# Two transformer blocks on one core: exponentials issued two by two, keys in the fourth PSUM bank, value products one gate or up product later

### Which function is being tuned?

```python
c_q = _layernorm(x @ W_d_q.T + b_d_q, ...)            # 85 columns
q = (c_q @ W_u_q.T + b_u_q)                           # 16 heads of 16, half of each rotated
kv_n = _layernorm(c_kv[..., :128], ...)
kv = kv_n @ W_u_kv.T + b_u_kv                         # keys (8 a head) and values (16 a head)
scores = jnp.einsum('bhqd,bhkd->bhqk', q_full, k_full) * scale
probs = jax.nn.softmax(jnp.where(causal, scores, -jnp.inf), axis=-1)
y = jnp.einsum('bhqk,bhkd->bhqd', probs, v)           # then y @ W_o.T + b_o
...
inter = gelu(x @ Wg.T) * (x @ Wu.T)                   # 2048 wide, weights dequantized from 4 bits
out = inter @ Wd.T
```

### What was edited?

On ScalarE two exponentials are issued, then the copies of fills that are ready; the second part of `b1`'s keys (`k_second`) goes behind the first four exponentials, and its third part (`k_third`, VectorE) likewise. Keys are computed in `ring[3]`, with waits to suit; values wait for the query remainder in place of the key remainder. `values(., 2)` stands behind the next gate product and `values(., 3)` behind the next up product. `latents(b1 + 1)` goes ahead of `turn_y(b1)`. VectorE makes the last high part ahead of `normalize(., 1)`, and makes high parts by a reduction of one element in place of a copy.

```diff
 def back(c):
+                if c >= 4 and c % 4 == 0:
+                    pe.wait_ge(s_kr, 4 * (c // 4) - 2)
 def up_k(nb):
-                pe.wait_ge(s_qr, 2 * nb + 2)
+                if nb % 2:
+                    pe.wait_ge(s_mT, nb)
-                    o = ring[2][:, m * SEQ:(m + 1) * SEQ]
+                    o = ring[3][:, m * SEQ:(m + 1) * SEQ]
 def up_v(nb):
-                pe.wait_ge(s_kr, 2 * nb + 2)
+                pe.wait_ge(s_qr, 2 * nb + 2)
 def turn_max(nb):
+                if nb % 2 == 0:
+                    pe.wait_ge(s_kr, 2 * nb + 2)
 def values(nb, hg):     (hg == 0)
+                    pe.wait_ge(s_kr, 2 * (nb + 2 - nb % 2))
 TensorE, b0 (b1 alike with gate1(15), up1(15)):
                 down1(7)
+                gate1(9)
                 values(b0, 2)
-                gate1(9)
+                up1(9)
                 values(b0, 3)
-                up1(9)
 TensorE, end of b1:
                 down1(14)
-                turn_y(b1)
                 if g < G - 1:
                     normed(G + g + 1)
                     pe.wait_ge(s_act, T0 * G + (g + 1) * T1)
                     latents(b1 + 1)
+                turn_y(b1)
                 down1(15)
 ScalarE:
                 a.activation(exps(n), ring[f % 2][:, :], ACT.Exp, scale=SCALE).then_inc(s_e, 1)
-                if n % 3 != 1:
+
+            def probs_hi(nb, *fills):
+                for f in fills:
+                    n = 12 * nb + f
                     a.wait_ge(s_e, n + 1)
                     if n >= NP:
                         a.wait_ge(s_y, (n - NP) // 3 + 1)
...
+                def probs_rest(nb):
+                    probs_e(nb, 4, 5)
+                    probs_hi(nb, 5)
+                    probs_e(nb, 6, 7)
+                    probs_hi(nb, 6)
+                    probs_e(nb, 8, 9)
+                    probs_hi(nb, 8, 9)
+                    probs_e(nb, 10, 11)
+                    probs_hi(nb, 11)
...
                 gelu(7)
-                k_second(b1)
...
-                probs_e(b0, 0, 1, 2, 3)
+                probs_e(b0, 0, 1)
+                probs_hi(b0, 0)
+                probs_e(b0, 2, 3)
+                probs_hi(b0, 2)
+                k_second(b1)
+                probs_hi(b0, 3)
                 hi(7)
-                probs_e(b0, *range(4, 12))
+                probs_rest(b0)
 (b1 alike, without k_second; k_first and k_rest read ring[3])
 VectorE:
-                v.tensor_copy(ph[:, n % NP, :], exps(n)).then_inc(s_phd, 1)
+                v.tensor_reduce(ph[:, n % NP, :], exps(n).unsqueeze(2), AX.X, ALU.max).then_inc(s_phd, 1)
...
                 k_rest(b1)
-                k_third(b1)
-
                 bias_v(b1)
...
                 probs_lo(b0, 0)
+                k_third(b1)
                 probs_hi(b0, 1)
...
                 probs_lo(b0, 2)
+                probs_hi(b0, 3)
                 normalize(b0, 1)
-                probs_hi(b0, 3)
                 probs_lo(b0, 3)
 (b1 alike, without k_third)
```

More of the change, by code:

```diff
@@ L1248, in _ @@
                 down1(13)
+                gate1(15)
                 values(b1, 2)
-                gate1(15)
+                up1(15)
                 values(b1, 3)
-                up1(15)
                 down1(14)
-                turn_y(b1)
                 if g < G - 1:
@@ L1486, in k_first @@
                 for m in range(KD):
-                    a.activation(kp[:, 0, m, :], ring[2][:, m * SEQ:(m + 1) * SEQ], ACT.Identity,
+                    a.activation(kp[:, 0, m, :], ring[3][:, m * SEQ:(m + 1) * SEQ], ACT.Identity,
                                  bias=gb[:, C_BK + m:C_BK + m + 1]).then_inc(s_k0, 1)
@@ L1607, in _ @@
                     ln_std(G + g + 1)
-                probs_e(b1, 0, 1, 2, 3)
+                probs_e(b1, 0, 1)
+                probs_hi(b1, 0)
+                probs_e(b1, 2, 3)
+                probs_hi(b1, 2, 3)
                 hi(13)
-                probs_e(b1, *range(4, 12))
+                probs_rest(b1)
                 gelu(14)
@@ L2237, in k_rest @@
                 for m in range(KD):
-                    v.scalar_tensor_tensor(out=kf[:, m, :], in0=ring[2][:, m * SEQ:(m + 1) * SEQ],
+                    v.scalar_tensor_tensor(out=kf[:, m, :], in0=ring[3][:, m * SEQ:(m + 1) * SEQ],
                                            scalar=gb[:, C_BK + m:C_BK + m + 1], in1=kp[:, 0, m, :], op0=ALU.add,
@@ L2400, in _ @@
                 probs_lo(b1, 2)
+                probs_hi(b1, 3)
                 normalize(b1, 1)
-                probs_hi(b1, 3)
                 probs_lo(b1, 3)
```

### What does the profiler show before the change?

One profiled execution on the slowest core, in us unless ns is written; L12 is line 12 of the kernel. 1 busy time (PEld: TensorE's weight loads), 2 busy tenths in 40 slices (PEclk: granted clock), 3 DMA queues, 4 the chain that ended last, 5 costly groups with the idle time before them and its releaser, 6 DMA issues.

```text
span 710.1 us, 12732 instructions
## 1 busy us (share of the span) xinstructions
PE 666.0 (94%) x4396; PEld 530.0 (75%) x4396; DVE 485.9 (68%) x954; ACT 389.6 (55%) x691; POOL 364.1 (51%) x303
## 2 busy tenths in 40 slices
PE   8999999898979899999999999999999999999996
PEld 4777778787968877777777767777767777776774
DVE  6889876467565748583867687485958476568655
ACT  4654433355545644754864482775465395449173
POOL 3334768756655534462746264454547362326463
PEclk9999999999999899999999999999999999999999
DMA  8566746788965667030025021004303000302100
GB/s 305 186 208 219 270 172 222 237 301 250 293 206 185 216 201 235 16 76 2 1 79 129 2 58 35 2 1 127 82 6 87 1 2 31 85 6 57 34 2 30
DMA packets 66802, 82.72 MB, mean 116 GB/s; under 512 B 7090, under 2 KB 50354, under 8 KB 66738
## 3 DMA queue, kind: packets, MB, share of 16 engines
q1 hardware_dynamic: 63156, 73.39, 32.7%
q0 software_dynamic: 3072, 8.39, 3.7%
q10 hardware_dynamic: 512, 0.13, 0.1%
HBM read 40.34 MB, written 28.84 MB: 97 GB/s over the span
## 4 chain that ended last, share of the span: by engine, by line
PE 66%; DVE 12%; ACT 10%; issue 8%; POOL 2%; another core or an unknown queue 1%; ACTq 1%; POOLq 0%; DVEq 0%
PE acc L658 5%; PE acc L660 4%; PE acc L659 4%; PE pm L660 3%; PE pm L658 3%; PE pm L659 3%; PE ring L658 3%; PE ring L660 3%; PE ring L659 3%; PE ring L1025 3%; PE ring L1019 3%; PE pv L658 2%; PE pv L660 2%; PE pv L659 2%; PE ring L1052 2%
## 5 line engine op out<-in xcount | busy, mean ns | idle before, releaser
L1626 POOL TENSOR_TENSOR hl<-hf,hh 128x512 fp32r<-128x512 f32 (+1 forms) x76 | 101.7, 1339 | 207.2 <-ACT hh L1306 207.0
L1306 ACT ACTIVATE hh<-hf 128x512 fp32r<-128x512 f32 (+1 forms) x76 | 47.5, 629 | 79.2 <-DVE hf L2196 60.7
L658 PE MATMUL acc<-hh,wh 128*128 128x512 f32 (+1 forms) x168 | 72.0, 428 | 3.1 <-POOL hl L1626 3.1
L2260 DVE TENSOR_REDUCE mx<-ring 128x2 f32<-128x512 f32 (+1 forms) x96 | 61.6, 684 | 8.1 <-PE ring L1025 8.1
L660 PE MATMUL acc<-hl,wh 128*128 128x512 f32 (+1 forms) x168 | 66.6, 396 | 0.0
L659 PE MATMUL acc<-hh,wl 128*128 128x512 f32 (+1 forms) x168 | 66.3, 394 | 0.0
L2196 DVE TENSOR_TENSOR hf<-hf,pv 128x512 f32<-128x512 f32 x64 | 43.6, 681 | 30.7 <-PE pv L660 27.3
L1779 POOL TENSOR_TENSOR pl<-act,ph 128x512 f16<-128x512 f32 x32 | 42.6, 1333 | 28.8 <-ACT ph L1521 25.9
L1498 ACT ACTIVATE hf<-pm 128x512 f32<-128x512 f32 x56 | 33.3, 595 | 40.2 <-PE pm L660 34.0
L658 PE MATMUL pv<-xh,wh 128*128 128x512 f32 x128 | 54.0, 422 | 0.0
L660 PE MATMUL pv<-xl,wh 128*128 128x512 f32 x128 | 51.2, 400 | 0.0
(11 more groups left out here) (301 smaller groups left out, 2048.6 us busy)
## 6 DMA issues: line engine op xcount, KB each, us to landing
w4s<-w4hl SPq DMA_DIRECT2D x16, 512.0 KB, 4.1
ws<-qs SPq DMA_DIRECT2D x12, 512.0 KB, 5.0
qT<-qp SPq DMA_DIRECT2D x96, 64.0 KB
kT<-kp SPq DMA_DIRECT2D x96, 64.0 KB
xs<-yg SPq DMA_DIRECT2D x2, 2944.0 KB, 12.6
ys<-act SPq DMA_DIRECT2D x22, 256.0 KB
stage<-w SPq DMA_DIRECT2D x8, 608.0 KB, 5.4
xh<-xs SPq DMA_DIRECT2D x12, 256.0 KB
```

Of the source, the lines that this page charges most:

```text
L658: pe.matmul(o, w_hi, x_hi, start=first, stop=False, skip_group_check=True)
L1306: a.activation(h_parts(n)[0][0:rows, :], hf[0:rows, n % 2, :], ACT.Copy).then_inc(s_hh, 1)
L1626: return pool.tensor_tensor(dst, src, hi.bitcast(F32), ALU.subtract)
L2260: v.tensor_reduce(mx[:, i, h0:h0 + nh], ring[j % 2][:, :].rearrange("p (n k) -> p n k", n=nh), AX.X, ALU.max).then_inc(s_mx, 1)
```

### What were the times without the change?

| | before |
|---|---|
| time, median of 3 runs (lowest to highest) | 714.02 us (712.72 to 715.18) |
| time of the profiled execution; its span | 711.93 us; 710.1 us |
| TensorE (PE) busy | 666.0 us, 94% |
| TensorE weight loads (PEld), beside the matmuls | 530.0 us, 75% |
| VectorE (DVE) busy | 485.9 us, 68% |
| ScalarE (ACT) busy | 389.6 us, 55% |
| GpSimd (POOL) busy | 364.1 us, 51% |
| granted TensorE clock | 0.988 of full speed |

### What was expected?

TensorE, busy 94% of the span, was taken as the bound, so only its waits counted. Gross gain 9 us less 6.7 us for the later third value product: 2.3 us faster, 711.7 us, 80% range 707 to 716.5.

### Faster or slower?

The kernel now needs 1.4% more time.

| | before | changed kernel |
|---|---|---|
| median of 10 runs each (lowest to highest) | 714.9 us (709.38 to 717.85) | 724.69 us (720.65 to 729.56) |
| ratio to before, 95% interval | 1 | 1.0141 (1.0107 to 1.0175) |
| span of the profiled execution | 710.1 us | 722.5 us |
| granted TensorE clock over that span | 0.988 | 0.978 |

The account below looks back on a forecast made before the run.

Parts of the forecast that it names:

- The waits that would go: TensorE's waits before transposed scores, value latents' product and keys, 12.8 us in eight batches: gross gain 9 us.
- 9.3 us ahead of the transposed scores: TensorE's wait for ScalarE's exponentials; issuing them two by two was counted to remove 60%, 5.6 us.
- 3.5 us ahead of keys and values: Waits of 1.8 us before the value latents' product and 1.7 us before the keys: nearly all goes.
- The price of the later value product: Third value product delays normalization, next gated tile and its down product: 2.1 us a group, 8.4 in four, 6.7 counted.
- The way to the other side: Longer chain costs 1.4 us in all eight batches, 11.2 us, against 9 gained: about 717 us; slower overall given 0.22.
- the later turn of y: Second batch's output turned later: adds 0.3 us in three groups, within the case for a slower kernel.
- The reduce in place of the cast: VectorE's high parts made by a reduction instead of a cast: priced at nothing.

### Why was the prediction wrong?

I forecast 711.7 us, 2.3 us faster than before: 9 us gained by waits that go, 6.7 us lost by a later value product. The changed kernel took 724.69 us against 714.9, 1.4% slower.

**Which bound, and where the change acts.** I took TensorE, busy 94%, as the bound, and counted only its waits. That was right: VectorE lost 15 us of work and the kernel got slower.

**The waits that would go.** I forecast that of 9.3 us ahead of the transposed scores 5.6 would go, because the other engines were nearly full, and nearly all of 3.5 us ahead of keys and values. In the changed kernel none of these waits is left in the trace, 12.8 us, and 2.3 us of waits ahead of value products that I had not counted went too. Against that came waits that I had not counted either: the first scores waited 3.2 us for the keys' transfer, the next group's latents 3.1 us for the low part of their input. All waits but those ahead of up products fell from 18.6 to 8.6 us, 10.0 us, so the 9 us were about right in size, partly by luck: what I left out on either side nearly cancels. The gain did not reach the end even without the late value product. With the order of gate, value and up products put back, and all else of the change kept, the kernel took 713.66 us, 0.39% below the one before, and its second block 2.7 us less: value and up products together waited 8.8 us where the kernel before had 2.5. TensorE came sooner to a VectorE that was no further on. That VectorE now makes its last high part (0.67 us) ahead of the second normalization may add to this; it was not run alone.

**The price of the later value product: the step that failed.** I saw that the multiplication of the gated tile stands behind the third normalization on VectorE. But I followed it to the wrong end, the down product that needs the tile, and so priced a stall of 6.7 us in all there, since a whole up product and a value product lay between. That stall did not come: waits ahead of down products were 2.2 us before and 1.9 us after. The first to need that multiplication is the up product of the next tile, because there is one bank `pv` for all of them: `up1` waits for `s_h`, which says that VectorE has read the bank. The change put this up product directly behind the third value product. Nothing lay between, and the wait was 1.85 to 2.18 us a batch, 16.9 us in eight. This is the main cause of the measured outcome. The same order alone, on the kernel before, made it 3.4% slower (742.32 us). Putting the order back in the changed kernel made it 0.4% faster than before. And multiplying the tile ahead of the normalization cut the waits to about 1.26 us each and brought the changed kernel back to the time of before (717.6 us, ratio 1.0001). The 1.26 us that stay end with the tile's GELU and VectorE's last low part, which finish within 0.02 us of each other.

**What the rows held.** The trace of before had the answer: tile 8's multiplication ended at 656.24 us and the up product started at 656.32 us, without a wait but with only 0.08 us to spare. The change took away the gate product and a value product from in front of the up product.

**The clock.** I priced no change of it. In four stretches of 17 to 25 us around these waits the granted clock is 0.90 to 0.93, where before it is 1.00: TensorE is at 1.2 GHz in place of 2.4 GHz for part of each. Behind such waits matmuls of 512 columns start about 0.42 us apart in place of 0.23. The second block took 11.1 us longer than before, of which 6.9 us are waits (16.9 new, 10.0 less elsewhere), and the other 4.2 us fit the lower clock. With the tile multiplied ahead of the normalization, the clock stayed at 1.00 in these places and the block was 3.9 us shorter beyond its shorter waits. With the waits filled by matmuls whose sum nobody reads the clock stayed at 1.00 too and the profiled second block was 3.3 us shorter, in spite of 3.0 us more of waits and filling, though the kernel's time, 724.81 us, did not differ beyond its interval. Of twelve executions of the changed kernel, the two at a granted clock of 0.988, that of the kernel before, took 720.65 and 720.94 us, still about 6 us above the median before, and the others (0.975 to 0.981) 724.23 to 729.56 us: the clock is part of the loss, not most of it. The Trainium skill, "TensorE: Matmul & The Clock Gate", section "What's actually happening", says that the gate follows how busy the array has been lately and has two levels, half and full. The trace agrees on the levels (0.50 and 1.00 in windows of 1 us near 667 us). The falls came behind waits, but behind four of eight nearly equal ones; what decides which is open.

**The way to the other side.** For the case that the kernel gets slower I had named the full 1.4 us of the later value product in all eight batches and 0.3 us in three groups for the later turn of y: 717 us. The late turn cost nothing that shows; instead the latents, which now come first, waited 3.1 us. The right part of the change stood as the cost, with 11.2 us where 16.9 us of waits and some 4 us of lower clock were measured, and at the wrong product.

**The reduce in place of the cast**, priced at nothing: VectorE's high parts fell from 0.99 us on average (31.6 us in 32) to 0.68 us (21.8 us), and GpSimd's low parts from 85.0 to 80.6 us. It stands in the 0.4% and was not run alone.

### What carries over to other kernels?

Before moving a product, list every wait in its own code, also the one for the buffer that it overwrites, and not only those of its readers. Do the same for the product that moves up next to it. A row without idle time may be 0.1 us from a wait: look at when the last thing it depends on ended. On an engine at 94%, relieving the wait for one neighbour partly exposes the next (here 6.3 us of new waits for a transfer and an input, beside the 16.9 us); count a gain only as far as the next producer is early.

### What did the runs show of the hardware?

A wait of 2 us can cost TensorE more than 2 us. Behind waits of 1.84 us (the order alone) the granted clock fell to 0.50 in seven of the eight places, behind waits of 1.85 to 2.18 us (the whole change) in four of eight, though TensorE was busy 83 to 91% of the 17 to 25 us around those four. Behind waits of about 1.27 us in the same places it stayed at 1.00. What decides in which place it falls is not shown. The order alone lost 25.1 us in the second block with only 14.0 us more of waits.

VectorE's cast of 128x512 from fp32 to fp16 took 0.41 us where GpSimd was still (at 653.46 us) and 1.38 us beside a GpSimd subtraction (at 649.20 us), 0.99 us on average; the reduction over one element took 0.67 to 0.69 us in all 32. A row of the group of the cast in the kernel before, and of the reduction in the changed kernel (count, busy us, mean ns, idle before):

```profile
L2289 DVE CAST ph<-act 128x512 f16<-128x512 f32 x16 | 16.3, 1022 | 15.8 <-ACT act L1516 15.8
```

```profile
L2315 DVE TENSOR_REDUCE ph<-act 128x512 f16<-128x512 f32 x16 | 11.0, 685 | 8.8 <-ACT act L1522 8.2
```

The Trainium skill, "SBUF — State Buffer", section "Who interferes with whom", states that a cast can take the port pair that VectorE and GpSimd share and that a reduction never contends on trn2. This case agrees: the cast varies from 0.41 to 1.39 us, the reduction does not vary.

The first block, which the change does not touch, ended between 253.3 and 261.6 us in the profiled executions of these kernels. A single execution is therefore no measure of 1%: the second block alone, or the medians, are.
